# One table of (count, weight) pairs, filled in the stage that places the ordered edges

### Which function is being tuned?

```python
# layer 0: agg[v] = sum over edges (u, v) of h[u]; as a matrix, the COUNT of each pair (u, v) is needed
deg_out = jnp.maximum(segment_sum(ones, src, N), 1.0); deg_in = jnp.maximum(segment_sum(ones, dst, N), 1.0)
h = x * rsqrt(deg_out)[:, None]
agg = segment_sum(h[src], dst, N)
h = relu((agg * rsqrt(deg_in)[:, None]) @ W + b); return h / norm(h)
# layer 1: row = src, col = dst; as a matrix, the summed WEIGHT of each pair is needed
deg = segment_sum(ew_sl, row_sl, N); dinv = where(deg > 0, rsqrt(deg), 0.0)
h7 = segment_sum((h6 @ W)[col_sl] * (dinv[row_sl] * ew_sl * dinv[col_sl])[:, None], row_sl, N) + b
return relu(h7 @ W1 + b1) @ W2 + b2
# layer 2 goes over the edges sorted by (dst, edge_type); layer 3 has three attention layers over
# the edges with self-loops, of which the last is computed densely here, with the COUNT of each pair
```

### What was edited?

The two tables become one, with a count and a weight in each cell. `fill_tables` and `build_tables` go; the zeros are stored while the edges are read and counted, and the first add waits for them. `place_and_build` does in one pass over the 416 columns what `build` and `place_edges` did: a column now has one add of pairs (8 bytes a row) and one scatter of records. The in-degrees are summed from the key histogram, and the out-degrees and weight sums come from one bf16 product per column, with each weight in three bf16 pieces. `order2` is as before. Layer 0 reads blocks of pairs, with two buffers in place of three, and uses every second element. Layer 1 reads whole rows of pairs and transposes them on TensorE (`aggregate_turned`), where before the weight sat at the transposed cell in its own table. The third attention layer reads pairs, too.

```diff
-def build_tables(nc, st, stage, src, dst, weight, count_table, weight_table, zero_tables):
...
-                def body(c, k, which):
-                    for g in which:
-                        pool.wait_ge(cell_ready[g], c + 1)
-                        pool.wait_ge(merged_ready[g], c + 2)
-                        for n, table in enumerate(tables[g]):
-                            pool.wait_ge(added[g][n], c * 16 + 16 * RING)
-                            pool.sem_inc(tick, 1)
-                            pool.indirect_dma_start(out=table, out_offset=bass.IndirectOffsetOnAxis(ap=cell[g][:, k, n:n + 1], axis=0),
-                                                    in_=merged[g][:, k, n:n + 1], in_offset=None, compute_op=ALU.add).then_inc(added[g][n], 16)
...
-                def body(c, k, which):
-                    for g in which:
-                        w = len(tables[g])
-                        for s in added[g]:
-                            dve.wait_ge(s, c * 16 + 16)
...
-        block_in = sb("block_in", [P, 3, TILES, P])
+        block_in = sb("block_in", [P, 2, TILES, 2 * P])
...
-                    if t >= 3:
-                        sp.wait_ge(multiplied, t - 2)
-                    sp.dma_start(block_in[:, t % 3, :, :], view[:, :, t * P:(t + 1) * P]).then_inc(loaded[t % 3], 16)
-                    if mask is not None and t >= 2:
+                    if t >= 2:
...
-                            last = nc.tensor.transpose(turned[:, n % 4, j * P:(j + 1) * P], block_in[:, t % 3, c + j, :], st.ident[:, :])
+                            last = nc.tensor.transpose(turned[:, n % 4, j * P:(j + 1) * P], block_in[:, t % 2, c + j, 0:2 * P:2], st.ident[:, :])
...
-                        last = nc.tensor.matmul(acc[:, t % 2, 0:D], block_in[:, t % 3, c, :], src[:, c, :],
+                        last = nc.tensor.matmul(acc[:, t % 2, 0:D], block_in[:, t % 2, c, 0:2 * P:2], src[:, c, :],
...
-    aggregate(nc, st, "l1_sum", weight_table, st.b, WeightedSum(st.a, st.b, st.deg_weight, d["L1_gnn_b"]), None)
+    aggregate_turned(nc, st, "l1_sum", table, st.b, WeightedSum(st.a, st.b, st.deg_weight, d["L1_gnn_b"]))
...
-                        sp.dma_start(count_in[:, n % 4, 0:w], view[c * P:(c + 1) * P, at:at + w]).then_inc(loaded[n % 4], 16)
+                        sp.dma_start(count_in[:, n % 4, 0:w, :].rearrange("p n o -> p (n o)"), view[c * P:(c + 1) * P, 2 * at:2 * (at + w)]).then_inc(loaded[n % 4], 16)
...
-def fill_tables(nc, stage, tables, value, parts):
-                    for k in range(parts):
-                        sp.dma_start(rows[:, k * run:(k + 1) * run], fill[:, :]).then_inc(stored, 16)
-                sp.wait_ge(stored, 16 * parts * len(tables))
...
+def read_edges(nc, st, stage, order, src, dst, kind, weight, lanes, zero_run, zero_tables, filled):
...
+                sp.wait_ge(zero_ready, 1)
+                for table in zero_tables:
+                    cells = table.rearrange("(p r) f -> p (r f)", p=P)
+                    for at in range(0, cells.shape[1], zero_run.shape[1]):
+                        n = min(zero_run.shape[1], cells.shape[1] - at)
+                        sp.dma_start(cells[:, at:at + n], zero_run[:, 0:n]).then_inc(filled, 16)
...
+                link(nc.vector.scalar_tensor_tensor(out=lanes.pair_key[:, :], in0=records[:, :, 0], scalar=float(PITCH), in1=records[:, :, 1],
+                                                    op0=ALU.mult, op1=ALU.add))
+                dve.sem_inc(keyed, 1)
...
+def in_degrees(nc, st, stage, count):
...
+                for m in range(8):
+                    last = nc.tensor.matmul(degree[:, 0:TILES], pick[:, m, :], count[:, m:8 * TILES:8], start=(m == 0), stop=(m == 7))
...
+def place_and_build(nc, st, stage, order, lanes, start, table, filled, fills):
...
+                pool.wait_ge(filled, 16 * fills)
+                for c in range(cols):
+                    n, k = c // RING, c % RING
+                    if k == 0:
+                        pool.wait_ge(cells_ready, n + 1)
+                        pool.wait_ge(merged_ready, n + 1)
+                        pool.wait_ge(placed, n + 1)
+                    if c:
+                        pool.wait_ge(added, 16 * c)
+                    pool.indirect_dma_start(out=table, out_offset=bass.IndirectOffsetOnAxis(ap=cell[:, n % 3, k:k + 1], axis=0),
+                                            in_=merged[:, n % 3, k, :], in_offset=None, compute_op=ALU.add).then_inc(added, 16)
+                    pool.indirect_dma_start(out=order.table, out_offset=bass.IndirectOffsetOnAxis(ap=place[:, c:c + 1], axis=0),
+                                            in_=records[:, c, :], in_offset=None).then_inc(sent, 16)
+                pool.wait_ge(added, 16 * cols)
...
+                    nc.tensor.matmul(sums[n % 2][:, 2 * k:2 * k + 2], same[:, c % (2 * RING), :], lanes.addend[:, c, :],
+                                     start=True, stop=True).then_inc(summed, 1)
+                    nc.tensor.matmul(hist[:, 0:4 * TILES], hot_src[:, c % (2 * RING), :], hot_node[:, n % 2, k, :, :].rearrange("p a t -> p (a t)"),
+                                     start=False, stop=(c == cols - 1), skip_group_check=True).then_inc(histed, 1)
...
+                def take_sums(n):
+                    act.wait_ge(summed, n * RING + RING)
+                    if n >= 3:
+                        act.wait_ge(added, 16 * (n - 2) * RING)
+                    nc.scalar.copy(merged[:, n % 3, :, :].rearrange("p k a -> p (k a)"), sums[n % 2][:, 0:2 * RING]).then_inc(merged_ready, 1)
...
+                    o = slice(n * RING, n * RING + RING)
+                    plain = hot_node[:, n % 2, :, 0, :]
+                    link(nc.vector.tensor_tensor(plain, iota_b[:, 0:TILES].unsqueeze(1).to_broadcast([P, RING, TILES]),
+                                                 lanes.src_high[:, o].unsqueeze(2).to_broadcast([P, RING, TILES]), ALU.is_equal))
+                    nc.vector.tensor_tensor(hot_node[:, n % 2, :, 1:4, :], plain.unsqueeze(2).to_broadcast([P, RING, 3, TILES]),
+                                            lanes.pieces[:, o, :].unsqueeze(3).to_broadcast([P, RING, 3, TILES]), ALU.mult).then_inc(nodes_hot, 1)
...
+                def compare(c):
+                    slot, at = c // ROWS % SLOTS, c % ROWS
+                    if c >= RING:
+                        dve.wait_ge(compared, c - RING + 1)
+                        dve.wait_ge(pair_compared, c - RING + 1)
+                    nc.vector.scalar_tensor_tensor(out=junk[:, c % RING, :], in0=rows[:, slot, at, 0, :], scalar=key[:, c:c + 1], in1=below[:, :],
+                                                   op0=ALU.is_equal, op1=ALU.mult, accum_out=earlier[:, c:c + 1]).then_inc(compared, 1)
+                    nc.vector.scalar_tensor_tensor(out=junk_pair[:, c % RING, :], in0=rows[:, slot, at, 2, :], scalar=lanes.pair_key[:, c:c + 1], in1=below[:, :],
+                                                   op0=ALU.is_equal, op1=ALU.mult, accum_out=repeated[:, c:c + 1]).then_inc(pair_compared, 1)
+                    if c >= 2 * RING:
+                        dve.wait_ge(histed, c - 2 * RING + 1)
+                    nc.vector.tensor_scalar(hot_src[:, c % (2 * RING), :], iota_b[:, 0:P], lanes.src_low[:, c:c + 1], None, ALU.is_equal)
+                    nc.vector.tensor_scalar(same[:, c % (2 * RING), :], rows[:, slot, at, 2, :], lanes.pair_key[:, c:c + 1], None, ALU.is_equal).then_inc(sames, 1)
...
+                def put(n):
+                    o = slice(n * RING, n * RING + RING)
+                    dve.wait_ge(based, n * RING + RING)
+                    dve.wait_ge(compared, n * RING + RING)
+                    dve.wait_ge(pair_compared, n * RING + RING)
+                    if n >= 3:
+                        dve.wait_ge(added, 16 * (n - 2) * RING)
+                    link.mark(nc.vector.tensor_tensor(position[:, o], earlier[:, o], base[:, o], ALU.add))
+                    link(nc.vector.scalar_tensor_tensor(out=again[:, n % 2, :], in0=repeated[:, o], scalar=0.0, in1=lanes.aside[:, o], op0=ALU.is_gt, op1=ALU.mult))
+                    nc.vector.tensor_tensor(place[:, o], position[:, o], pad_row[:, o], ALU.add).then_inc(placed, 1)
+                    nc.vector.tensor_tensor(cell[:, n % 3, :], again[:, n % 2, :], lanes.pair_key[:, o], ALU.add).then_inc(cells_ready, 1)
...
+                for c in range(cols):
+                    if c + 2 < cols:
+                        make_hots(c + 2)
+                    if c % RING == 0:
+                        if c // RING + 2 < cols // RING:
+                            turn_low(c // RING + 2)
+                        if c // RING + 1 < cols // RING:
+                            make_nodes(c // RING + 1)
+                    compare(c)
+                    look_up(c)
+                    if c % RING == RING - 1:
+                        put(c // RING)
...
```

(199 more changed lines are left out.)

429 lines of the change are left out of this document (230 added, 199 removed).

### What does the profiler show before the change?

One profiled execution on the slowest core, in us unless ns is written; L12 is line 12 of the kernel. 1 busy time (PEld: TensorE's weight loads), 2 busy tenths in 40 slices (PEclk: granted clock), 3 DMA queues, 4 the chain that ended last, 5 costly groups with the idle time before them and its releaser, 6 DMA issues. The chain is left out here.

```text
span 11224.8 us, 120573 instructions
## 1 busy us (share of the span) xinstructions
PE 7045.3 (63%) x25982; PEld 4738.4 (42%) x25982; DVE 6051.5 (54%) x22165; ACT 2213.5 (20%) x7236; POOL 5190.0 (46%) x4764
## 2 busy tenths in 40 slices
PE   0455554773668679967976646689666366275538
PEld 0344443342566447645633324466444244123425
DVE  0566665996723241124435575441377577786633
ACT  0111110120100110011020010013277277243002
POOL 0788885373710450053007747400177276054746
PEclk9999999875587789678986666689877677697558
DMA  8222221130242465063056725400167367332237
GB/s 338 0 0 0 0 0 8 69 122 32 103 135 86 162 202 133 17 200 125 20 221 207 197 83 156 108 9 11 50 185 174 87 185 170 103 93 62 48 83 246
DMA packets 942026, 1188.28 MB, mean 106 GB/s; under 512 B 379296, under 2 KB 757754, under 8 KB 926641
## 3 DMA queue, kind: packets, MB, share of 16 engines
q0 software_dynamic: 313840, 482.96, 19.1%
q1 hardware_dynamic: 602214, 676.81, 18.5%
q10 hardware_dynamic: 25488, 23.21, 0.6%
HBM read 860.27 MB, written 322.23 MB: 105 GB/s over the span
## 5 line engine op out<-in xcount | busy, mean ns | idle before, releaser
L1991 POOL DMA_INDIRECT order_table<-order_records,order_place_place x672 | 660.0, 982 | 250.1 <-issue 217.0
L752 POOL DMA_INDIRECT edge_weights<-build_merged,build_cell x416 | 651.6, 1566 | 154.1 <-issue 137.0
L752 POOL DMA_INDIRECT edge_counts<-build_merged,build_cell x416 | 646.4, 1554 | 137.0 <-issue 104.2
L353 POOL IOTA f_gate_ranks<- 128x8 int32 (+2 forms) x4 | 0.6, 138 | 1321.4 <-POOLq L172 1311.7
L2432 PE MATMUL l_sums_acc<-l_sums_term,l_sums_hot 128*128 128x257 f32 x928 | 407.4, 590 | 205.1 <-issue 197.1
L2224 PE MATMUL l_scores_own_q<-l_scores_q_in,l_scores_hot 128*128 128x256 f32 x928 | 385.3, 569 | 214.4 <-DVE l_scores_hot L2238 102.0
L2420 POOL DMA_INDIRECT l_sums_v_in<-value_rows,l_source_rows x464 | 450.9, 972 | 145.4 <-issue 92.1
L2212 POOL DMA_INDIRECT l_scores_k_in<-key_rows,l_source_rows x464 | 447.1, 964 | 147.8 <-issue 128.0
L773 PE MATMUL build_keyrow<-identity,build_keycol 128*128 128x128 f32 x416 | 197.3, 474 | 492.1 <-DVE build_keycol L841 492.1
L2006 PE MATMUL order_place_found<-order_place_snap,order_place_low_turned 128*128 128x200 f32 (+1 forms) x1344 | 467.7, 441 | 0.0
L780 PE MATMUL build_sums<-build_addend,build_same 128*128 128x2 f32 x832 | 244.2, 363 | 354.5 <-DVE build_same L855 354.5
(11 more groups left out here) (875 smaller groups left out, 19517.3 us busy)
## 6 DMA issues: line engine op xcount, KB each, us to landing
order_place_rows<-order_key_rows SPq DMA_DIRECT2D x42, 2048.0 KB
edge_counts<-clear_fill SPq DMA_DIRECT2D x10, 4002.5 KB, 50.0
edge_weights<-clear_fill SPq DMA_DIRECT2D x10, 4002.5 KB, 91.5
l_sum_block_in<-edge_counts SPq DMA_DIRECT2D x25, 1600.0 KB
l_sum_block_in<-edge_weights SPq DMA_DIRECT2D x25, 1600.0 KB, 8.1
l_2s_count_in<-edge_counts SPq DMA_DIRECT2D x150, 256.0 KB, 2.6
order_part<-l_sums_total SPq DMA_DIRECT2D x232, 132.0 KB, 2.5
order_part<-l_0p_total SPq DMA_DIRECT2D x232, 132.0 KB
```

The lines of the kernel that those rows point to most:

```text
L752: pool.indirect_dma_start(out=table, out_offset=bass.IndirectOffsetOnAxis(ap=cell[g][:, k, n:n + 1], axis=0), in_=merged[g][:, k, n:n + 1] ...
L1991: pool.indirect_dma_start(out=order.table, out_offset=bass.IndirectOffsetOnAxis(ap=place[:, c:c + 1], axis=0), in_=records[:, c, :], in_of ...
```

### How fast was the old version?

| | us |
|---|---|
| median of 3 runs | 11262.31 (11258.99 to 11272.95) |
| the profiled execution | 11226.5 |
| its span | 11224.8 |
| `clear`: first store of zeros issued | 22.8 |
| `build`: first add to a table, last add | 297.5, 1884.6 |
| `order`: histogram of keys complete | 2080.1 |
| `place_edges` of `order`: first scatter, last scatter | 2129.6, 2671.5 |
| layer 0 `aggregate`: first table load issued, last product | 3167.7, 3517.7 |
| layer 1 `aggregate`: first table load issued, last product | 4258.7, 4539.8 |

### Faster or slower?

The edit saved 4.7% of the run time.

The changed kernel takes 10741.5 us (median; 10735.4 to 10742.6) where the kernel before took 11266.3 us beside it: a ratio of 0.9533, with a 95% interval of 0.9517 to 0.955. It is 4.7% faster, and 361.5 us slower than the 10380 us of the prediction.

A forecast was written before the change was run, and what follows sets the result against it. GpSimd was taken to bound the kernel where the change acts: the loop ends 997 us earlier, less 80 us for layer 1, 30 for layer 0 and perhaps 5 for the third attention layer, giving 10380 us, range 10260 to 10570.

The forecast's parts named there:

- The main cause of the gain: Building and placing loops: merged, one add and one scatter per column, ending near 1675 us instead of 2672, 997 us less.
- the pace of the merged loop: Merged loop: GpSimd's add, scatter and two gaps, with some stretching by broadcasts, 3.3 us per column, 1373 us for 416 columns.
- the way to a slower kernel: Merged loop: every add's landing stretched to 6.9 us, loop ending at 3170 us, kernel about 11870 us; chance of slower 0.03.
- where the zeros hide: Kernel start: zero stores hidden behind reading and counting the edges, about 245 us, with the first add at 300 us.
- the 115 us assumed: Layers reading the table: time given back, 80 us for layer 1, 30 for layer 0, perhaps 5 for the third attention layer.
- Plus 80 us: Layer 1: gains layer 0's transposes, its 271 us going towards 337, and copies out of PSUM cost a little more.
- dearer copies: Layer 1: copies out of PSUM cost a little more, included in the plus 80 us.
- Plus 30 us: Layer 0: loads double from 8.1 to at most 16.2 us against 13.5 us of TensorE, one buffer fewer; at most about 70.
- 5 us more: Third attention layer: loses perhaps 5 us.
- VectorE stayed below: Merged loop: VectorE's work about doubles to an estimated 2.2 us per column and stays below GpSimd's.

### Why was the prediction right in its direction and wrong in its size?

**The main cause of the gain held.** The kernel got faster because one of two adds per column and a whole second loop over the columns are gone. Before, GpSimd spent 3.82 us per column on two adds and later 1.31 us on a scatter; after, one loop of 3.95 us does both. With the stages before it, the last scatter went out at 2095 us in place of 2671.5, 576 us earlier. Of these, some 92 us were lost again, nearly all in the layers that read the table, and the kernel ended 485 us earlier by its span (11224.8 to 10740.3). By the measured times it went from 11266.3 to 10741.5 us, a ratio of 0.9533.

**The step that failed: the pace of the merged loop.** The prediction added GpSimd's instructions and gaps to 3.2 us per column, saw that an add lands 3.0 us after its issue, called that just within, allowed 0.1 us for stretching by the broadcasts, and took 3.3 us. Measured were 3.95 us, and 0.65 us x 416 = 270 us of the expected gain are lost there. The cause is the chain of landings: each add may start only when the add before it has landed, and with 3.1 us of landing against 3.2 us of GpSimd work there was no slack for anything that stretches a landing. The kernel before had more slack: its adds went to two tables in turn, so 3.82 us lay between two adds to one table against 3.0 us of landing, and no broadcasts ran in its building loop. GpSimd waited there for landings for 17 us in all, against 349 us in the merged loop. With the adds going to two tables in turn, so that none waits for its neighbour, a column took 3.19 us, which is GpSimd's work alone (1.57 and 1.01 us on average, and two gaps of 0.30 us), and the kernel took 10424.5 us beside 11247.9 us for the kernel before. With the scatter left out, 1.3 us of GpSimd's work per column, a column still took 3.87 us. So the work was sized well, and it did not bound the loop.

**What stretches the landings.** The broadcast of key rows, 768 KB once in four columns, goes out shortly after an add, and the next add then follows 5.1 us after it on average in place of 3.4 us. The packets in the trace show the delay itself. The 128 packets of an add start 2.1 us after its issue and take 0.5 us. For the third add of each four the broadcast's packets of 6 KB run from 1.7 to 4.4 us after the issue (medians), and the add's own start only after 3.8 us and end with them. With the broadcasts left out the third add's packets, too, start after 2.1 us, and a column took 3.49 us, so the broadcasts account for 0.47 of the 0.76 us per column that the chain costs. The other 0.29 us are the plain landing, with a pause of about half a microsecond at the head of every group of four whose origin stays open. The Trainium skill says in "DMA: Bandwidth & Descriptors", section "Queues, rings and completion order", that each DMA engine goes round the queues that hold work for it and drains a whole packet of one before it turns to the next; that the packets of an add on one queue wait while those of a broadcast on another run agrees with it, though the trace does not tell which engine carried which packet. The prediction did name this mechanism, as the way to a slower kernel at 6.9 us for every add; it was real, but it struck one add in four.

**The second step that failed: where the zeros hide.** The prediction let them run behind the reading and counting of the edges, with a first add at 300 us. It went at 452 us. The stores were issued in the reading stage, SyncE could issue one only every 2.1 us, and no stage begins before all engines have ended the one before: reading, which VectorE had done at 65 us, lasted until 250 us, and only then came the counting, in place of beside it. With the same stores issued in the counting stage instead, the first add went at 308 us and the kernel was about 141 us faster, at 10584.7 us beside 11247.9 us for the kernel before. A transfer that nobody waits for can still hold a stage through the engine that issues it.

**How the miss adds up.** The loop took 1641 us in place of 1373 and began 152 us later than assumed, 420 us together; some 23 us less were given back than the 115 us assumed. That makes 397 us. The miss is some 36 us smaller because the execution whose moments the prediction used took 11226.5 us, while the median that it subtracted from is 11262.

**What was given back was sized well in sum.** Plus 80 us were expected for layer 1, which now transposes its blocks: it went from 281 to 363 us, plus 82. The products take 338 us in place of 271, as layer 0's 337 had let expect. The other 15 us were put down to dearer copies, but they lie ahead of the first product, which now comes 24 us after the first load in place of 10, so that part came out by luck. Plus 30 us were expected for layer 0: it went from 350 to 363 us, plus 13, since twice the bytes landed in 11.9 us and not in up to 16.2 us, inside the 13.5 us that TensorE needs for a block. For the third attention layer 5 us more were expected, and about 2 were measured.

**VectorE stayed below, as expected.** It is busy for about 838 us in the loop, whether the main stretch of the loop lasts 1630 us, 1430 us without broadcasts or 1320 us with two tables, so about 2.0 us per column against the predicted 2.2.

### What carries over to other kernels?

Where operations must wait for each other's landing, count the chain and the issuing engine's work separately; where the two were nearly equal, as here, the chain decided, because other traffic made one landing in four later. Merging two targets into one can take away the slack that hid such a chain, as it did here. Alternating between two targets (here two tables, of which the second would have to be cleared and summed, at a price that no run shows) took the chain off the path. And a store that nobody waits for should be issued in a stage whose other engines are busy for as long as the issuing takes.

### What did the runs show of the hardware?

- An indirect add of 128 rows costs the same for 8 bytes a row as for 4: 1.56 against 1.55 us of GpSimd (medians), and 3.1 against 3.0 us to landing. A scatter without addition takes 0.98 us of GpSimd and lands after 2.2 us (medians). The Trainium skill, "Perfetto Trace Analysis", section "DMA Instruction — SWDGE (GPSIMD)", says that the end which the profiler shows for such an instruction is the end of making descriptors and not of moving the data; the 1.56 us beside a landing of 3.1 us agree.
- The stage that orders the second edge list lasted 494 us in both kernels, although TensorE's granted clock was 0.50 of full speed there before (2673 to 3167 us), its lower level of 1.2 GHz, and 1.00 after (2097 to 2591 us), 2.4 GHz. Ahead of that stage, TensorE had been busy for 344 of 542 us before (2130 to 2672 us, at 0.71 on average) and for 630 of 1630 us after (460 to 2090 us, at 1.00). VectorE was busy for about 350 us of the stage in both.
